# A four-layer graph network: node inputs copied into the node table, gather buffers doubled, layer statistics taken in pairs

## The edit

- The node table is 528 columns wide instead of 400. Its first 128 columns get a copy of `x`, written in the gcn stage by 196 DRAM-to-DRAM transfers of 256 KB; the two bias columns are filled by four transfers for each chunk instead of eight.
- Setup gathers `x` at `dst` and stores it by chunk (before: at `src`). In gcn these rows are loaded by a plain DMA; the gather of `x` at `dst` by GpSimd is gone there.
- In sage1 one gather of 272 columns brings the inputs and the sums of a source row (before: 144 columns, and a plain load for the inputs).
- Gather buffers of gcn, sage1, sage2, mean, and those of the source rows in mlp, are double.
- Layer statistics: one `bn_stats` over two interleaved tiles instead of one for each tile, two for a chunk instead of four; the four `bn_aggr` of a chunk are gone. The square root takes the sum of squares with a scale of 1/128.
- All priorities in `TIMES` but those of final are new, and so the orders of all stages (that of final too: its list of nodes is shorter).

```diff
@@ -36,8 +36,10 @@
...
-W1, W2, WT = 144, 272, 400
+AG, W1, W2, WT = 128, 272, 400, 528
...
@@ -421,8 +412,7 @@
...
-LN = (("stats", VECTOR, 790), ("mean_var", VECTOR, 310), ("std", SCALAR, 205), ("rstd", VECTOR, 95),
-      ("shift", VECTOR, 80), ("norm", SCALAR, 1545))
+LN = (("stats", VECTOR, 680), ("std", SCALAR, 205), ("rstd", VECTOR, 95), ("shift", VECTOR, 80), ("norm", SCALAR, 1545))
...
@@ -434,27 +424,31 @@
...
-        self.st = sb(name + "_stats", [P, T, 6], F32)
-        self.mv = sb(name + "_mean_var", [P, T, 2], F32)
+        self.st = sb(name + "_stats", [P, T, 3], F32)
...
+def pair_stats(nc, st, x):
+
+
+    for t in range(0, T, 2):
+        last = nc.vector.bn_stats(st[:, t:t + 2, :].rearrange("p t k -> p (t k)"), x[:, t:t + 2, :].rearrange("p t f -> p f t"))
+    return last
...
-        tiles(lambda t: nc.vector.bn_stats(b.st[:, t, :], x[:, t, :])).then_inc(done, 1)
-    if name == pre + "mean_var":
-        dve.wait_ge(done, at.before(i, name))
-        tiles(lambda t: nc.vector.bn_aggr(b.mv[:, t, :], b.st[:, t, :])).then_inc(done, 1)
+        pair_stats(nc, b.st, x).then_inc(done, 1)
...
-        nc.vector.scalar_tensor_tensor(out=b.sh[:, :], in0=b.mv[:, :, 0], scalar=-1.0, in1=b.rs[:, :],
+        nc.vector.scalar_tensor_tensor(out=b.sh[:, :], in0=b.st[:, :, 1], scalar=-1.0, in1=b.rs[:, :],
...
@@ -462,7 +456,7 @@
...
-        nc.scalar.activation(b.sd[:, :], b.mv[:, :, 1], ACT.Sqrt, bias=eps).then_inc(done, 1)
+        nc.scalar.activation(b.sd[:, :], b.st[:, :, 2], ACT.Sqrt, bias=eps, scale=1.0 / D).then_inc(done, 1)
...
@@ -591,6 +585,13 @@
...
+def copy_rows(eng, table, x, filled, n):
+
+
+    a, b = n * CH, min((n + 1) * CH, N)
+    eng.dma_start(table[a:b, 0:D], x[a:b, :]).then_inc(filled, 16)
...
@@ -731,24 +732,24 @@
...
-                tiles(lambda t: gather(pool, pace, xs[c][:, t, :], inp["x"], k.gsrc[:, i * G + c, t:t + 1], gathered[c]))
+                tiles(lambda t: gather(pool, pace, xd[c][:, t, :], inp["x"], k.gdst[:, i * G + c, t:t + 1], gathered[c]))
...
-                sp.dma_start(chunk_rows(tb.xs, i, c), flat(xs[c][:, :, :])).then_inc(kept[c], 16)
+                sp.dma_start(chunk_rows(tb.xd, i, c), flat(xd[c][:, :, :])).then_inc(kept[c], 16)
...
@@ -789,8 +790,10 @@
...
-                fill_rows(act, tb.node, 0, W1, k.zero[:, 0:W1], filled, c)
-            fill_tail(act, tb.node, 0, W1, k.zero[:, 0:W1], filled)
+                fill_rows(act, tb.node, AG, W1, k.zero[:, 0:WS], filled, c)
+            fill_tail(act, tb.node, AG, W1, k.zero[:, 0:WS], filled)
+            act.dma_start(tb.node[N:R, 0:D].rearrange("(p z) f -> p z f", z=PADX),
+                          k.zero[0:(R - N) // PADX, 0:D].unsqueeze(1).to_broadcast([(R - N) // PADX, PADX, D])).then_inc(filled, 16)
...
@@ -1269,11 +1278,13 @@
...
-        FILL = ("weigh", "x_mean_var", "x_norm", "y", "lead", "match", "combine", "keep")
-        nodes = ([Node("weigh", VECTOR, 260, after=(("fetch3", 1, 0),))]
-                 + ln("x_")
-                 + [Node("y", VECTOR, 1060, after=(("put_y", 1, 0),)), Node("put_y", SYNC, 450, after=(("y", 0, 0),), main=False)]
-                 + fetch_nodes(4, "y")
+        FILL = ("weigh", "x_stats", "x_norm", "y", "lead", "match", "combine", "keep")
+        FILLS = len(FILL) // 2
+        nodes = (ln("x_", after=(("get_x", 1, 0),))
+                 + [Node("weigh", VECTOR, 260, after=(("fetch1", 1, 0),)),
+                    Node("y", VECTOR, 1060, after=(("put_y", 1, 0),)), Node("put_y", SYNC, 450, after=(("y", 0, 0),), main=False),
+                    Node("get_x", SYNC, 450, after=(("y", 0, 0),), main=False)]
+                 + fetch_nodes(2, "weigh", 1)
...
@@ -1309,10 +1320,22 @@
...
-                    fill_rows(sp, tb.node, W1, WT, k.b12[:, :], e.filled, i * G + c, 2 * q, 2)
+                    if q < FILLS:
+                        fill_rows(sp, tb.node, W1, WT, k.b12[:, :], e.filled, i * G + c, 4 * q, 4)
+                    elif ((i * G + c) * FILLS + q - FILLS) * CH < N:
+                        copy_rows(sp, tb.node, inp["x"], e.filled, (i * G + c) * FILLS + q - FILLS)
...
+                if name == "get_x" and not is_last(i, c):
+                    sp.wait_ge(e.done[c], at.after(i, "y"))
+                    load_x(i + 1, c)
+
+            def load_x(i, c):
+                sp.dma_start(flat(x[c][:, :, :]), chunk_rows(tb.xd, i, c)).then_inc(e.side_in[c], 16)
...
@@ -1332,25 +1355,21 @@
...
-                for t in (2 * n % T, 2 * n % T + 1):
-                    at_dst = k.gdst[:, i * G + c, t:t + 1]
-                    if n < 2:
-                        gather(pool, pace, x[c][:, t, :], inp["x"], at_dst, e.gathered[c])
-                    else:
-                        gather(pool, pace, sm[c][:, t, :], tb.small, at_dst, e.gathered[c])
+                for t in (2 * n, 2 * n + 1):
+                    gather(pool, pace, sm[c][i % 2][:, t, :], tb.small, k.gdst[:, i * G + c, t:t + 1], e.gathered[c][i % 2])
...
-                if name == "fetch0" and not is_last(i, c):
-                    pool.wait_ge(e.done[c], at.after(i, "y"))
+                if name == "fetch0" and not is_last(i, c) and i > 0:
+                    pool.wait_ge(e.done[c], at.after(i - 1, "weigh"))
...
@@ -1423,12 +1445,11 @@
...
-        nodes = (ln("x_", after=(("get_xs", 1, 0),))
-                 + [Node("counts", VECTOR, 100, after=(("fetch1", 1, 0),)),
-                    Node("root", SCALAR, 205), Node("self", VECTOR, 1060, after=(("put_x1", 1, 0),)),
-                    Node("get_xs", SYNC, 450, after=(("self", 0, 0),), main=False),
+        nodes = ([Node("counts", VECTOR, 100, after=(("fetch1", 1, 0),)), Node("root", SCALAR, 205)]
+                 + ln("x_")
+                 + [Node("self", VECTOR, 1060, after=(("put_x1", 1, 0),)),
                     Node("x1", VECTOR, 1060)]
-                 + fetch_nodes(2, "x1")
+                 + fetch_nodes(2, "x1", 1)
...
@@ -1439,8 +1460,7 @@
...
-        agg = [sb(f"agg{c}", [P, T, WS], F32) for c in L]
-        xs = [sb(f"xs{c}", [P, T, D], F32) for c in L]
+        w = [[sb(f"w{c}_{b}", [P, T, W1], F32) for b in range(2)] for c in L]
...
@@ -1491,13 +1503,13 @@
...
-                    gather(pool, pace, agg[c][:, t, :], tb.node, k.gsrc[:, i * G + c, t:t + 1], e.gathered[c])
+                    gather(pool, pace, w[c][i % 2][:, t, :], tb.node, k.gsrc[:, i * G + c, t:t + 1], e.gathered[c][i % 2])
...
-                if name == "fetch0" and not is_last(i, c):
-                    pool.wait_ge(e.done[c], at.after(i, "x1"))
+                if name == "fetch0" and not is_last(i, c) and i > 0:
+                    pool.wait_ge(e.done[c], at.after(i - 1, "x1"))
...
@@ -1516,21 +1528,20 @@
...
-                norm_vector(nc, dve, e.done[c], at, i, "x_", name, e.b[c], xs[c])
+                rows = w[c][i % 2]
+                norm_vector(nc, dve, e.done[c], at, i, "x_", name, e.b[c], rows[:, :, 0:D])
...
-                                                                   in1=xs[c][:, t, :], op0=ALU.mult, op1=ALU.add)).then_inc(e.done[c], 1)
+                                                                   in1=rows[:, t, 0:D], op0=ALU.mult, op1=ALU.add)).then_inc(e.done[c], 1)
...
-                    tiles(lambda t: nc.vector.scalar_tensor_tensor(out=x1[c][:, t, :], in0=agg[c][:, t, 0:D], scalar=dis[c][:, t:t + 1],
+                    tiles(lambda t: nc.vector.scalar_tensor_tensor(out=x1[c][:, t, :], in0=rows[:, t, AG:AG + D], scalar=dis[c][:, t:t + 1],
...
@@ -1748,7 +1759,7 @@
...
-                 + fetch_nodes(4, "plus_d")
+                 + fetch_nodes(2, "x2s", 1) + fetch_nodes(2, "plus_d", 0, 2)
...
@@ -1832,14 +1844,16 @@
...
-                        gather(pool, pace, a2[c][:, t, :], tb.node, k.gsrc[:, i * G + c, t:t + 1], e.gathered[c], W2)
+                        gather(pool, pace, a2[c][i % 2][:, t, :], tb.node, k.gsrc[:, i * G + c, t:t + 1], e.gathered[c][i % 2], W2)
...
-                        gather(pool, pace, w[c][:, t, :], tb.node, k.gdst[:, i * G + c, t:t + 1], gathered2[c])
+                        gather(pool, pace, w[c][:, t, :], tb.node, k.gdst[:, i * G + c, t:t + 1], gathered2[c], AG)
...
-                if name == "fetch0" and not is_last(i, c):
+                if name == "fetch0" and not is_last(i, c) and i > 0:
+                    pool.wait_ge(e.done[c], at.after(i - 1, "x2s"))
+                if name == "fetch2" and not is_last(i, c):
...
```

More of the change, by code:

```diff
@@ L37 @@
 FAR = 2.0 ** 25
-W1, W2, WT = 144, 272, 400
+AG, W1, W2, WT = 128, 272, 400, 528
 WS = 144
+PADX = 19
+assert (R - N) % PADX == 0 and (R - N) // PADX <= P
 KS, KD, EW, DISD, INVD, INVS, SKS, SKD = 0, 4, 8, 12, 16, 20, 24, 28
@@ L56 @@
 TIMES = {
-    "gcn": (99632, 78961, (
[37 rows of a table removed]
-    )),
[32 rows of a table removed]
-    )),
[26 rows of a table removed]
-    )),
-    "mlp": (92043, 77167, (
[40 rows of a table removed]
-    )),
-    "mean": (69180, 65545, (
[30 rows of a table removed]
+    "gcn": (112885, 75647, (
```

(114 more changed lines are left out.)

2 lines of the change are left out of this document (1 added, 1 removed), and 359 rows, old and new, of the table TIMES.

## What the kernel has to compute

```python
edge_index = jnp.stack([src, dst])          # 25,000 edges, 100,000 nodes, 128 features; dst is sorted
h = jnp.maximum(_layernorm(x, axis=-1), 0.0)
x = x + _L0_gnn_ref(h, edge_index, edge_weight)      # GCN
h = jnp.maximum(_layernorm(x, axis=-1), 0.0)
x = x + _L1_gnn_ref(h, edge_index, ...)              # two SAGE convolutions
h = jnp.maximum(_layernorm(x, axis=-1), 0.0)
x = x + _L2_gnn_ref(h, edge_attr_2, ..., edge_index) # MLP messages, update, layer norm with gamma and beta
h = jnp.maximum(_layernorm(x, axis=-1), 0.0)
x = x + _L3_gnn_ref(h, edge_index, ...)              # mean of neighbours
return x

def _layernorm(x, axis=-1, eps=1e-05):
    m = jnp.mean(x, axis=axis, keepdims=True)
    v = jnp.var(x, axis=axis, keepdims=True)
    return (x - m) / jnp.sqrt(v + eps)
```

## The kernel as it stood

| what | value |
|---|---|
| time, median of 3 runs (range) | 5075.74 us (5071.69 to 5084.2) |
| span of the profiled execution | 5060.6 us |
| time of the profiled execution itself | given only as its span |
| TensorE (PE) busy | 3780.0 us, 75% |
| VectorE (DVE) busy | 4095.2 us, 81% |
| ScalarE (ACT) busy | 3645.4 us, 72% |
| GpSimd (POOL) busy | 3833.6 us, 76% |
| DMA packets, bytes | 837,877, 864.14 MB, mean 171 GB/s |

### Its profile

One profiled execution on the slowest core, in us unless ns is written; L12 is line 12 of the kernel. 1 busy time (PEld: TensorE's weight loads), 2 busy tenths in 40 slices (PEclk: granted clock), 3 DMA queues, 4 the chain that ended last, 5 costly groups with the idle time before them and its releaser, 6 DMA issues. The chain is left out here.

```text
span 5060.6 us, 85606 instructions
## 1 busy us (share of the span) xinstructions
PE 3780.0 (75%) x21997; PEld 2986.0 (59%) x22311; DVE 4095.2 (81%) x20404; ACT 3645.4 (72%) x9165; POOL 3833.6 (76%) x3164
## 2 busy tenths in 40 slices
PE   6537777877677778888868888888788786766664
PEld 4326666665556666776745666666566565645443
DVE  7659999988999997887778788888699897756564
ACT  0048898987777777777768788888678686766564
POOL 7777887875777776888766877776588886777777
PEclk9868999988888899999979899999899898877777
DMA  8977777776666666766659889888466554333332
GB/s 253 320 216 211 195 199 201 199 194 151 161 159 158 152 142 147 163 153 154 144 143 257 240 242 256 233 243 207 123 142 153 131 132 101 103 93 95 96 95 70
DMA packets 837877, 864.14 MB, mean 171 GB/s; under 512 B 89656, under 2 KB 621174, under 8 KB 837382
## 3 DMA queue, kind: packets, MB, share of 16 engines
q1 hardware_dynamic: 512124, 566.02, 34.7%
q0 software_dynamic: 219520, 232.07, 26.8%
q10 hardware_dynamic: 105738, 60.56, 4.3%
HBM read 339.16 MB, written 523.51 MB: 170 GB/s over the span
## 5 line engine op out<-in xcount | busy, mean ns | idle before, releaser
L1238 POOL DMA_INDIRECT node<-sage_comb,leadd x392 | 635.2, 1620 | 181.3 <-DMA node<-sage_comb,leadd 99.8
L474 PE MATMUL dense_p<-ident,dense_h 128*128 128x128 f32 x1956 | 335.8, 299 | 348.4 <-ACT dense_h L468 338.7
L468 ACT ACTIVATE dense_h<-dense_x,dense_n_shift,dense_n_rstd 128x128 f32<-128x128 f32 x1304 | 534.1, 486 | 74.6 <-DVE dense_n_shift L457 73.5
L474 PEld LDWEIGHTS dense_p<-ident,dense_h 128*128 128x128 f32 x1956 | 236.5, 151 | 445.4 <-ACT dense_h L468 425.5
L1238 POOL DMA_INDIRECT sums<-mlp_same,leadh x196 | 320.5, 1635 | 129.0 <-issue 60.2
L484 PE MATMUL dense_p<-wT,dense_hT 128*128 128x128 f32 x2608 | 372.8, 290 | 51.3 <-ACT dense_hT L1073 21.7
L1238 POOL DMA_INDIRECT node<-gcn_comb,leads x196 | 322.8, 1647 | 99.2 <-issue 41.0
L484 PEld LDWEIGHTS dense_p<-wT,dense_hT 128*128 128x128 f32 x2608 | 374.6, 207 | 20.6 <-issue 6.2
L1238 POOL DMA_INDIRECT sums<-mean_comb,leads x196 | 323.5, 1651 | 82.9 <-DMA sums<-mean_comb,leads 43.0
L1073 ACT ACTIVATE dense_hT<-dense_p 128x512 f32<-128x512 f32 x489 | 285.5, 588 | 48.3 <-PE dense_p L474 47.2
L465 ACT ACTIVATE dense_n_std<-dense_n_mean_var,eps 128x4 f32<-128x4 f32 x652 | 188.9, 294 | 154.1 <-DVE dense_n_mean_var L451 150.0
(11 more groups left out here) (322 smaller groups left out, 13951.4 us busy)
## 6 DMA issues: line engine op xcount, KB each, us to landing
node<-b SPq DMA_DIRECT2D x392, 256.0 KB
sums<-zero_row SPq DMA_DIRECT2D x392, 256.0 KB
node<-zero_row ACTq DMA_DIRECT2D x49, 1152.0 KB
dense_x<-in_x SPq DMA_DIRECT2D x163, 256.0 KB
out<-dense_y SPq DMA_DIRECT2D x163, 256.0 KB
x_src<-xs SPq DMA_DIRECT2D x49, 256.0 KB, 5.9
y_dst<-gcn_y SPq DMA_DIRECT2D x49, 256.0 KB, 3.5
sage_xs<-x_src SPq DMA_DIRECT2D x49, 256.0 KB, 3.1
```

The source lines that it names most:

```text
L468: tiles(lambda t: nc.scalar.activation(out[:, t, :], x[:, t, :], func, bias=b.sh[:, t:t + 1], scale=b.rs[:, t:t + 1])).then_inc(done, 1)
L474: return tiles(lambda t: nc.tensor.transpose(ps[:, t * P:(t + 1) * P], x[:, t, :], ident))
L1238: pool.indirect_dma_start(table, bass.IndirectOffsetOnAxis(ap=leads[:, i * G + c, t:t + 1], axis=0), e.comb[c][:, t, :], None, element_off ...
```

## Timing with the edit

Change in run time: -1.5%.

The changed kernel takes 4997.1 us (median; 4989.22 to 4999.07), against 5076.27 us before. The ratio is 0.9845, with a 95% interval of 0.9832 to 0.9858: 1.5% faster. The forecast was 4,810 us, 5% faster.

The account below looks back on a forecast made before the run. VectorE and GpSimd's back-to-back indirect DMAs bounded the kernel before. Gains of 90 us in gcn, 25 in sage1 and mean, 130 in sage2 and mlp, 15 in final sum to about 260, giving 4,810 us (4,690 to 4,920).

Parts of the forecast that it names:

- VectorE falls from 4,095 to about 3,440: Whole kernel: dropped aggregations (about 500 us) and cheaper statistics (160 us) cut VectorE's busy time, so it stops being the limit.
- Sage2 and mlp, which waited for dense chunks, give 130: Stages sage2 and mlp: said to have waited for dense chunks before the change, and to get 130 us shorter together.
- Gcn can shed some 90 us: Stage gcn: 196 gathers free 260 us of GpSimd, but ScalarE's load lets the stage lose only some 90 us.
- The forecast named the traffic: Stage gcn: the copy adds some 100 MB of DMA traffic to a share of 0.72; no time charged in the sum.
- ScalarE has 810 of 933 us in gcn, so it is next: Stage gcn: ScalarE, untouched by the change and busy 810 of 933 us, limits next, allowing 90 us gain, not 260.
- Sage1 and mean give 25, final 15: Sage1 and mean stay at GpSimd's pace and give 25 us together; final, with GpSimd 596 us busy plus gaps, gives 15.
- eight gathers and four adds a chunk "are the stage": Stage gcn before: gathers at 1.33 us and adds at 2.15 make 19.2 us a chunk, times 49 about 940, the stage.

## Looking back

### Why the prediction was wrong

The forecast was 4,810 us; the kernel takes 4997.1 us against 5076.27, a ratio of 0.9845. The direction was right, the size more than three times too large: 266 us forecast, 79 measured. The stages are setup, gcn, sage1, sage2, mlp, mean and final, in this order.

The main cause: behind gcn each stage runs near the pace of GpSimd's fixed sequence of indirect DMAs, and the change removes none of them there (392, 392, 588, 392 and 588 a stage, before and after), while in gcn, where it removes 196, its own copy fills the DMA engines. In the kernel before, GpSimd's busy time and the 0.3 us idle behind each indirect DMA already made 633 of 690 us in sage1, 635 of 668 in sage2, 903 of 997 in mlp, 643 of 676 in mean and 765 of 770 in final. The large thing that the change removes, VectorE's work, was hardly on the path: with the paired statistics alone and every engine's order kept, VectorE was busy 445 us less and the kernel 0.57% faster (5047.69 us, ratio 0.9943).

Point by point:

- "VectorE falls from 4,095 to about 3,440": it fell to 3616.6. The terms were nearly right: 256 interleaved elements took 0.377 us against 0.37 forecast, all aggregations (496 us against 500) went, and the statistics gave 142 us against 160. Two things made the sum too low. The other groups grew by 37 us, so that the groups' own times fell by 601 us in all; and busy time is a union, which fell by 479, as parts of the removed work had run under other instructions.
- "Sage2 and mlp, which waited for dense chunks, give 130": they gave 22 (668 to 659, 997 to 984). This was the step that failed. Nothing in the rows said that they waited for dense chunks, and by the sums above GpSimd left 127 us for everything else in the two together, so 130 was more than there was to gain. GpSimd was busy 517 of 667 and 726 of 997 us there. What ended its idle time was its own DMA before for 116 us in sage2 and 167 in mlp, and a compute engine for under 1 and 29. From the waits of the kernel before (sage2, then mlp; us, times, longest):

```profile
POOL sage_a L625 <- DMA sage_a<-node,gsrc: 46.7, 153, 0.3
POOL node L1238 <- DMA node<-sage_comb,leadd: 44.5, 146, 0.3
POOL node L1238 <- issue: 21.2, 9, 3.1
...
POOL sums L1238 <- issue: 60.2, 25, 5.3
POOL mlp_a L625 <- DMA mlp_a<-node,gsrc: 36.1, 118, 0.4
...
POOL sums L1238 <- ACT mlp_same L1263: 12.8, 1, 12.8
```

- Of the tests on load in the changed kernel, leaving out 234 gathers in sage1, sage2 and mean gave the most, 95 us (sage2 38); leaving out 268 us of ScalarE's busy time gave 14. In mlp and final no gather was left out, so for them GpSimd's pace rests on the sums above.
- "Gcn can shed some 90 us": it shed 30. The removed gathers were priced right, and GpSimd did get its idle time, but the copy raised the stage's DMA share from 0.72 to 0.92. With the copy moved to setup gcn took 869 us, with the bias fills moved too 834, against 910. The forecast named the traffic and gave it no term; it costs 41 us of gcn in the changed kernel, and 15 us (940 to 955) when the same copy is added to the kernel before.
- "ScalarE has 810 of 933 us in gcn, so it is next": wrong. With 92 us less of it there, gcn took 8 us less. Only at 834 us, with most DMA traffic away, is it busy 94%; that it is the limit there is likely and wasn't tested.
- "Sage1 and mean give 25, final 15": 13, 0 and -4.
- The new priorities were left out of the forecast. With the old ones in sage2, mlp and mean the changed kernel took 5073.69 us, ratio 1.0001: no gain at all. With the gather buffers single again it took 5041.43 us. And the statistics alone, on the kernel before, cost 0.3% (5090.94 us) when the priorities were merely cut to fit, 43 us more than with the order kept.
- The forecast's check that eight gathers and four adds a chunk "are the stage" proved little: busy time plus all idle time before makes up the stage for any engine. Only what ended the idle time tells.

How the 79 us divide can't be said as a sum. Old statistics put back into the changed kernel cost 252 and 270 us, old priorities 77, single buffers 44; on the kernel before the statistics alone gave 23, and statistics with doubled buffers under old priorities lost 59. The parts need each other, so VectorE's work, though its removal alone gave next to nothing, is not free in the changed kernel. What lies 3 to 6% below GpSimd's pace in sage1, sage2 and mean is open: the chain between the engines in a fixed order is one candidate, the load of ScalarE or TensorE another (TensorE was busy 90% of sage2 with the gathers left out). No run tells them apart.

The Trainium skill, page "DMA: Bandwidth & Descriptors", section "Specifications", gives 512 bytes as the smallest transfer at full rate. The trace roughly agrees: the copy's 100,000 packets of 512 bytes took, by the difference of the queue's shares, (38.7% x 4995.3 - 34.7% x 5060.6) x 16 = some 2,830 us of the engines, 28 ns each, where the packets of that queue before, 1,105 bytes in the mean, took 55 ns: a tenth less per byte. So the copy's price is not mainly one of short packets; the engines had little room.

### What to carry to other kernels

Before crediting work taken off a busy engine, ask in each stage whose idle time ends with its own last instruction: an engine that issues back to back can set the stage at 77% busy (final: 592 of 774 us), and the others' busy shares say little. A transfer added to spare a scarce issuer needs its own term: here it took the DMA share of gcn from 0.72 to 0.92 and cost 41 us. Where a static order was tuned to the old durations, time the same order first with the new durations; a refit of the order alone moved this kernel by 43 to 77 us, against a whole gain of 79.

### What the runs showed of the hardware

- Behind setup an indirect DMA of 128 rows occupied GpSimd for 0.99 to 1.04 us as a gather or a plain scatter and 1.63 to 1.65 us as an add, with 0.3 us idle behind nearly each; in setup, at a DMA share of 0.96, a gather took 1.17 us. A gather of 272 columns took about as long (1020 ns) as one of 128 columns (1002 ns). Letting it run one DMA further ahead didn't close the gap.
- Statistics over two interleaved tiles, read with a stride of 512 bytes, cost less than two of 128 elements: 0.377 us busy for 256 (420 ns), against 2 x 0.214 (276 ns each).
